# Moving attention probabilities in two halves, with gathers and an output read placed elsewhere

**Profile.** How to read it: one execution, slowest core, us unless ns; L and a number is a source line. 1 busy time by engine, 2 the same in 40 slices (tenths; PEclk the granted TensorE clock), 3 DMA queues, 4 the chain that set the end, 5 groups by cost and what they waited for, 6 DMA issues and landing times. The chain is left out here.

```text
span 1853.6 us, 35163 instructions
## 1 busy us (share of the span) xinstructions
PE 1677.3 (90%) x10658; PEld 1220.3 (66%) x10658; DVE 1367.5 (74%) x4454; ACT 1145.6 (62%) x3232; POOL 568.5 (31%) x866
## 2 busy tenths in 40 slices
PE   4599999999999999999999799999997767999887
PEld 3477777777777777766666467777675335887444
DVE  2688888888888887634324488888886889998786
ACT  1455555555555555522222388888997877886897
POOL 6322232222222222120000333333332413443454
PEclk9799999999999999999999899999999888999999
DMA  8667666666666666450000000000000000000011
GB/s 178 146 208 211 184 185 187 187 188 189 190 188 184 185 184 188 130 192 0 1 1 1 1 2 0 0 0 0 0 0 1 1 1 1 1 1 1 18 35 41
DMA packets 63871, 158.00 MB, mean 85 GB/s; under 512 B 8208, under 2 KB 21008, under 8 KB 55568
## 3 DMA queue, kind: packets, MB, share of 16 engines
q1 hardware_dynamic: 62224, 152.57, 27.7%
q0 software_dynamic: 1536, 4.20, 1.6%
HBM read 87.53 MB, written 69.21 MB: 85 GB/s over the span
## 5 line engine op out<-in xcount | busy, mean ns | idle before, releaser
L561 ACT ACTIVATE t_pr<-t_sm,t_nmx 128x256 f32<-128x256 f32 x512 | 253.3, 496 | 107.8 <-DVE t_nmx L414 107.8
L414 DVE CUSTOM_DVE_ANT_0 t_sm<-t_ring,t_mask 128x256 f32<-128x256 f32 x512 | 181.6, 421 | 128.2 <-PE t_ring L316 112.1
L294 PE MATMUL t_ring<-t_xT,t_wqk 128*128 128x256 f32 x1024 | 233.4, 381 | 0.8 <-ACT t_xT L578 0.8
L294 PEld LDWEIGHTS t_ring<-t_xT,t_wqk 128*128 128x128 f32 x1024 | 195.8, 191 | 27.7 <-ACT t_xT L578 1.1
L432 DVE TENSOR_SCALAR t_pr<-t_pr,t_rsu 128x256 f32<-128x256 f32 x512 | 156.6, 379 | 0.0
L570 ACT ACTIVATE t_at<-t_ring,t_bv 128x256 f32<-128x256 f32 x128 | 53.7, 471 | 163.3 <-PE t_ring L347 163.3
L316 PE MATMUL t_ring<-t_qk 64*128 64x256 f32 x1024 | 129.6, 393 | 27.3 <-DVE t_qk L422 25.2
L994 ACT ACTIVATE m_hid<-m_psH,m_bias 128x512 f32<-128x512 f32 x64 | 44.0, 688 | 175.5 <-PE m_psH L915 175.5
L443 DVE STREAM_TRANSPOSE t_st<-t_pr 128x1024 f32<-128x1024 f32 x124 | 146.7, 1221 | 0.0
L1742 ACT ACTIVATE r_pr<-r_sm,r_nmx 128x256 f32<-128x256 f32 x256 | 130.4, 509 | 14.6 <-DVE r_nmx L1616 14.6
L316 PEld LDWEIGHTS t_ring<-t_qk 64*128 64x128 f32 x1024 | 95.0, 189 | 60.5 <-issue 26.3
(11 more groups left out here) (315 smaller groups left out, 3935.6 us busy)
## 6 DMA issues: line engine op xcount, KB each, us to landing
t_blocks<-t_st SPq DMA_DIRECT2D x248, 256.0 KB, 4.1
t_pT<-t_blocks SPq DMA_DIRECT2D x62, 1024.0 KB, 4.8
out_dram<-b_res SPq DMA_DIRECT2D x16, 256.0 KB, 2.1
t_tokb<-in_tok_x_dram SPq DMA_DIRECT2D x16, 128.0 KB, 4.8
m_w<-in_mlp_W_dram SPq DMA_DIRECT2D x2, 1024.0 KB, 8.0
m_braw<-in_ter_w_dram SPq DMA_DIRECT2D x2, 1024.0 KB, 12.1
t_wqk<-in_tok_Wq_dram SPq DMA_DIRECT2D x4, 256.0 KB, 4.2
t_wqk<-in_tok_Wk_dram SPq DMA_DIRECT2D x4, 256.0 KB, 4.8
```

The lines of the kernel that those rows point to most:

```text
L294: m = pe.matmul(out[:, i * T:(i + 1) * T], wqk[:, u, j, k, i * P:(i + 1) * P], xT[:, k, :], start=(k == 0), stop=(k == KB - 1))
L414: m = dve.tensor_tensor_reduce(sm[:, i, j, :], ps_in[:, t * T:(t + 1) * T], mask[:, par, t, :], -1.0, UNSET, ALU.add, ALU.min, nmx[:, i, j ...
L561: m = nc.scalar.activation(pr[:, par, i, j, :], sm[:, i, j, :], ACT.Exp, bias=nmx[:, i, j:j + 1], scale=-1.0, accum_out=su[:, par, i, j:j ...
```

**Timings so far.**

| what | value |
| --- | --- |
| median of three runs | 1855.66 us |
| the profiled execution's own time | 1855.42 us |
| its span | 1853.6 us |
| TensorE matmul busy | 1677.3 us (90%) |
| VectorE busy | 1367.5 us (74%) |
| ScalarE busy | 1145.6 us (62%) |
| GpSimd busy | 568.5 us (31%) |
| DMA queue q1, share of 16 engines | 27.7% |

**Computes.**

```python
x = emb[tokens] + pos_emb[jnp.arange(s)][None, :, :]
x = layer_norm(x, ln1_g, ln1_b)
Q = (x @ Wq + bq).reshape(b, s, N_HEADS, D_HEAD).transpose(0, 2, 1, 3)
K = (x @ Wk + bk).reshape(b, s, N_HEADS, D_HEAD).transpose(0, 2, 1, 3)
V = (x @ Wv + bv).reshape(b, s, N_HEADS, D_HEAD).transpose(0, 2, 1, 3)
logits = jnp.einsum('bnsd,bntd->bnst', Q, K) / math.sqrt(D_HEAD)
logits = logits + causal[None, None, :, :] + pad_mask[:, None, None, :]
probs = jax.nn.softmax(logits, axis=-1)
attn = jnp.einsum('bnst,bntd->bnsd', probs, V)
attn = attn.transpose(0, 2, 1, 3).reshape(b, s, N_HEADS * D_HEAD)
attn_out = attn @ Wo + bo
x = x + layer_norm(attn_out, ln2_g, ln2_b)
```

**Modification.** Three things are changed, all in `token_attention`. The tiles `st`, `pT` and the DRAM buffer `blocks` get a leading dimension of two, for the two pairs of heads of a step; each half is written (four writes) as soon as its own transpose is done, read back on its own, and `pv` waits for each half ahead of its matmuls. The gathers of row 1 go ahead of the first row's norm; those of rows 2 to 7 come after the masks of row 1, those of rows 8 to 15 after its affine part. The sum of `psO` with the output bias becomes `tail_read` and is done in step 2 of the next row, no longer in step 3 with the statistics. (`pt_evac` indexes `pT` accordingly.)

```diff
@@ -136,7 +136,7 @@
         b2 = sb("b2", [P, D], F32)
         bo = sb("bo", [P, D], F32)
         tokb = sb("tokb", [P, 2, T], I32)
-        pT = sb("pT", [P, 2, QB, NT, 2 * P], F32)
+        pT = sb("pT", [P, 2, 2, QB, NT, P], F32)
         pads = sb("pads", [P, T], F32)
         causal = sb("causal", [P, NT, T], F32)
         mask = sb("mask", [P, 2, NT, T], F32)
@@ -153,7 +153,7 @@
         sm = sb("sm", [P, 2, HP * NT, T], F32)
         nmx = sb("nmx", [P, 2, HP * NT], F32)
         pr = sb("pr", [P, 2, 2, HP * NT, T], F32)
-        st = sb("st", [P, 2, QB, NT, 2 * P], F32)
+        st = sb("st", [P, 2, 2, QB, NT, P], F32)
         su = sb("su", [P, 2, 2, HP * NT], F32)
         rsu = sb("rsu", [P, 2, HP * NT], F32)
         at = sb("at", [P, 2, T], F32)
@@ -179,9 +179,9 @@
         d_prep, d_tail, pads_ready, p_prep, p_tail = (s_(n) for n in ("d_prep", "d_tail", "pads_ready", "p_prep", "p_tail"))
         row_loaded = [s_(f"row_loaded{i}") for i in range(2)]
         xe_ready, turned = s_("xe_ready"), s_("turned")
-        moved = [s_(f"moved{u}") for u in range(DOUBLES)]
-        parted = [s_(f"parted{u}") for u in range(DOUBLES)]
-        blocks = nc.dram_tensor("t_blocks", (2, QB, 32, QB, NT * 2 * P), F32, kind="Internal").ap()
+        moved = [s_(f"moved{i}") for i in range(2)]
+        parted = [s_(f"parted{i}") for i in range(2)]
+        blocks = nc.dram_tensor("t_blocks", (2, 2, QB, 32, QB, NT * P), F32, kind="Internal").ap()
         d_passed, p_passed = s_("d_passed"), s_("p_passed")
         seam1, seam2 = s_("p_eps1"), s_("p_eps2")
 
@@ -241,16 +241,18 @@
             def moves(s):
 
                 u, par = s % DOUBLES, s % 2
-                sp.wait_ge(turned, 2 * s + 2)
+                for i in range(2):
+                    sp.wait_ge(turned, 2 * s + i + 1)
+                    for g in range(QB):
+                        sp.dma_start(blocks[par, i, :, :, g, :].rearrange("j b c -> b j c"),
+                                     st[g * 32:(g + 1) * 32, par, i, :, :, :].rearrange("p j k c -> p j (k c)")).then_inc(parted[i], 16)
                 if s > 1:
                     bank, n = booked("PV%d" % u, s // DOUBLES)
                     sp.wait_ge(full[bank], n)
-                for g in range(QB):
-                    sp.dma_start(blocks[par, :, :, g, :].rearrange("j b c -> b j c"),
-                                 st[g * 32:(g + 1) * 32, par, :, :, :].rearrange("p j k c -> p j (k c)")).then_inc(parted[u], 16)
-                sp.wait_ge(parted[u], 16 * QB * (s // DOUBLES + 1))
-                sp.dma_start(pT[:, par, :, :, :].rearrange("p g k c -> p (g k c)"),
-                             blocks[par].rearrange("j b g c -> (j b) (g c)")).then_inc(moved[u], 16)
+                for i in range(2):
+                    sp.wait_ge(parted[i], 16 * QB * (s + 1))
+                    sp.dma_start(pT[:, par, i, :, :, :].rearrange("p g k c -> p (g k c)"),
+                                 blocks[par, i].rearrange("j b g c -> (j b) (g c)")).then_inc(moved[i], 16)
 
             for s in range(B * DOUBLES - 2):
                 moves(s)
@@ -338,14 +340,16 @@
                     for i in range(2 * HP):
                         settled("T%d.%d" % (turned_by[1], i), turned_by[0])
                 else:
-                    need(pe, moved[u], 16 * (b + 1))
+                    need(pe, moved[0], 16 * (b * DOUBLES + u + 1))
                 out, done = claim("PV%d" % at_step, turn)
                 for i in range(2):
+                    if i and not turned_by:
+                        need(pe, moved[1], 16 * (b * DOUBLES + u + 1))
                     for k in range(NT):
                         for h in range(HP):
                             c = i * P + h * DH
                             m = pe.matmul(out[h * DH:(h + 1) * DH, i * T:(i + 1) * T], vs[:, u, k, c:c + DH],
-                                          pT[:, u % 2, :, k, c:c + DH].rearrange("p g (t a) -> p t g a", a=32),
+                                          pT[:, u % 2, i, :, k, h * DH:(h + 1) * DH].rearrange("p g (t a) -> p t g a", a=32),
                                           start=(k == 0), stop=(k == NT - 1), skip_group_check=True)
                 m.then_inc(done, 1)
 
@@ -436,11 +440,12 @@
 
                 s, par = b * DOUBLES + u, u % 2
                 if not isinstance(b, int) or s > 1:
-                    inside, v = two_before(b, u)
-                    need(dve, moved[v], 16 * (inside + 1))
+                    for i in range(2):
+                        need(dve, moved[i], 16 * (s - 1))
+                        carried(dve, d_passed)
                 for i in range(2):
                     dve.wait_ge(pn_ready, 2 * s + i + 1)
-                    dve.transpose(st[:, par, :, :, i * P:(i + 1) * P].rearrange("p j k (h a) -> p h j k a", a=32),
+                    dve.transpose(st[:, par, i, :, :, :].rearrange("p j k (h a) -> p h j k a", a=32),
                                   pr[:, par, i, :, :].rearrange("p h (j b k) -> p (h j) k b", b=32, k=NT)).then_inc(turned, 1)
 
             def prep_stats(b):
@@ -463,14 +468,18 @@
                                           ALU.subtract, ALU.mult)
                 m.then_inc(xn_ready, 1)
 
-            def tail_stats(b):
+            def tail_read(b):
 
                 need(dve, wo_done, b + 1)
                 need(dve, res_ready, b)
                 for t in range(NT):
                     m = dve.tensor_tensor(ao[:, t, :], psO[:, t * D:(t + 1) * D], bo[:, :], ALU.add)
                 m.then_inc(ao_read, 1)
+
+            def tail_stats(b):
+
                 dve.wait_ge(ao_read, b + 1)
+                carried(dve, d_passed)
                 for t in range(NT):
                     m = dve.bn_stats(st2[:, t, :], ao[:, t, :])
                 m.then_inc(d_tail, 1)
@@ -505,6 +514,8 @@
                         q_evac(u + 1, b, u)
                     elif not final:
                         q_evac(0, b, u)
+                    if u == 2 and not first:
+                        tail_read(b - 1)
                     if u == 0 and not final:
                         prep_stats(b + 1)
                     if u == 1 and not final:
@@ -539,6 +550,7 @@
             dve.wait_ge(pn_ready, 2 * (B * DOUBLES - 1))
             normalise(B * DOUBLES - 1, 1)
             lead()
+            tail_read(B - 1)
             tail_stats(B - 1)
             tail_norm(B - 1)
 
@@ -580,9 +592,8 @@
             def pt_evac(par, turn, at_step):
                 for i in range(2):
                     for h in range(HP):
-                        c = i * P + h * DH
                         ps_in, done = emptied("T%d.%d" % (at_step, 2 * i + h), turn)
-                        nc.scalar.activation(pT[:, par, :, :, c:c + DH].rearrange("p g k c -> p (g k) c"),
+                        nc.scalar.activation(pT[:, par, i, :, :, h * DH:(h + 1) * DH].rearrange("p g k c -> p (g k) c"),
                                              ps_in[:, :].rearrange("p (c d) -> p c d", d=DH), ACT.Copy).then_inc(done, 1)
 
             def v_evac(b, u):
@@ -682,6 +693,11 @@
                 carried(pool, p_passed)
                 pool.tensor_tensor(xe[:, :, :], H[:, bass.ts(b, NT), :], pos[:, :, :], ALU.add).then_inc(xe_ready, 1)
 
+            def gather(t, done):
+                pool.indirect_dma_start(out=H[:, t, :], out_offset=None, in_=a["emb"],
+                                        in_offset=bass.IndirectOffsetOnAxis(ap=index[:, t:t + 1], axis=0)
+                                        ).then_inc(done, 16)
+
             def batch(b, par, first, final):
                 if not final:
                     if first:
@@ -689,11 +705,16 @@
                     positions(b + 1)
                     rstd(b + 1, var1, mv1, rs1, seam1, rstd1)
                     masks(b + 1, 1 - par, (b + 1) * 8 + (16 if par else 8))
+                    if first:
+                        for t in range(2 * NT, TILES // 2):
+                            gather(t, gathered)
                     prep_affine(b + 1)
                 if not first:
                     rstd(b - 1, var2, mv2, rs2, seam2, rstd2)
                     tail_affine(b - 1)
                 else:
+                    for t in range(TILES // 2, TILES):
+                        gather(t, gathered)
                     pool.wait_ge(gathered, 16 * (TILES - 2 * NT))
 
             pool.memset(ident[:, :], 0.0)
@@ -707,20 +728,13 @@
             pool.wait_ge(consts, 2)
             pool.wait_ge(indexed, 1)
 
-            def gather(t, done):
-                pool.indirect_dma_start(out=H[:, t, :], out_offset=None, in_=a["emb"],
-                                        in_offset=bass.IndirectOffsetOnAxis(ap=index[:, t:t + 1], axis=0)
-                                        ).then_inc(done, 16)
-
             for t in range(NT):
                 gather(t, gathered0)
+            for t in range(NT, 2 * NT):
+                gather(t, gathered1)
```

(4 more changed lines are left out.)

**Forecast.** TensorE was taken to bound the token attention, the first 850 us or so, so only its waits could go: 21.5 + 8 + 4.5 = 34 us off 1855.7 gave 1822 us, range 1812 to 1835.

**Effect.** Change in run time: -1.6%.

The changed kernel takes 1824.83 us (median of 4 runs, 1824.32 to 1826.03) against 1855.92 us for the kernel before in the same comparison: a ratio of 0.9837, 95% interval 0.9821 to 0.9852, or 31.1 us less. The profiled execution's span is 1823.3 us.

What follows compares the result with a forecast made beforehand.

Steps and rivals of the forecast that it cites:

- 21.5 us from the stall at the start: Start: the 25.2 us wait behind DVE's query copy mostly goes, VectorE going on at about 32 us; 21.5 us off.
- 8 us from the earlier read of psO: Token attention: reading psO a step early uses idle VectorE time and removes most of 9.2 us of TensorE waits; 8 us.
- 4.5 us from the moves in halves: Token attention: moving probabilities in halves takes 4.5 of the 8.9 us that TensorE waits for them.
- the recorded idle time is the most that such waits can give: Token attention, first 850 us or so: TensorE binds, so the change can give at most what its short waits hold.
- the step that took only 2 us off for the last sixteen gathers: Start: last 16 gathers land at about 78 us, row 2's statistics want them at 75 us; 2 us taken off.
- The eight writes were costed at 0.67 us each: Moves in halves: eight writes at 0.67 us each take 5.4 us to issue.
- The second half was put at about where the whole had landed: Moves in halves: second half lands about where the whole did, and is wanted 1 us later.
- The way to the other side: Moves: halves occupy transfer engines like wholes, landing 1 to 1.5 us late in 62 steps; 1897 us; slower 0.06.

**Why the prediction held in its sum and missed in its terms.**

The prediction said 1822 us (1812 to 1835), as 34 us off in three terms: 21.5 us from the stall at the start, 8 us from the earlier read of psO, 4.5 us from the moves in halves. Measured were 1824.83 us and 31.1 us off. That the sum held is luck: one term was too large by about 14 us and the others too small by about 12 us. Each change by itself, in the kernel before (1856.69 us), took off 3.9 us (the gathers), 11.7 us (the read) and 12.9 us (the halves).

Below, a step is four heads of one row of tokens, counted through from 0 to 63, four to a row, and kernels are compared by when TensorE starts the scores of a step.

**The main cause of the gain.** Two small waits that came back in every row of tokens went away, worth 24.1 us of the 31.1 us by the starts of the scores from step 7 to step 63. They are the wait for VectorE's read of `psO` and the wait for the probabilities on their way through DRAM. With the earlier read of psO alone the kernel took 1844.98 us instead of 1856.69 us; with the halved moves alone it took 1843.76 us. The rest, 7.2 us, is what is left of the stall's 22.2 us. TensorE is busy nearly without a gap in this stretch, so each wait that goes shows in the end. The prediction held that the recorded idle time is the most that such waits can give, 9.2 us and 8.9 us, 18.1 us together; that premise failed, as the 24.1 us show.

**The stall at the start.** The cause was read rightly: GpSimd issued 30 gathers ahead of the position sum of row 1, VectorE stood for 24.46 us behind it and TensorE behind VectorE. With the sum put ahead, the scores of step 2 came 22.2 us sooner. What failed is the step that took only 2 us off for the last sixteen gathers. It asked when they would have landed (at 78 us) and when VectorE would want row 2 for its statistics (at 75 us). VectorE did wait 2.1 us there, but by luck: the sum of row 2 waited 9.5 us for the last gathers, which were there at 85.8 us, and VectorE wanted the row only at 85.0 us, since the steps had slipped as well. The step did not ask what the gathers would run beside. Before, GpSimd issued the gathers from 17.6 to about 55 us, ahead of the first move through DRAM, and from about 41 us TensorE stood anyway; after, they run beside the first moves on the same 16 DMA engines. From 37 to 62 us a half's write takes 4.6 us to land instead of 2.3, its read back 7.6 us instead of 4.2, and TensorE waits at the values products up to 3.8 us at a time and loses clock besides. Of the 22.2 us, 15 were lost again by step 6. The changed kernel without the gathers of rows 2 to 15 was 24.2 us ahead at step 7 and took 1808.50 us; with all gathers, but twelve of them moved to where GpSimd was idle, ahead of the first move, it took 1814.62 us. With the gathers moved and nothing else, the kernel took 1852.76 us instead of 1856.69 us (ten executions, 1847.70 to 1858.93 us).

**The earlier read.** The mechanism was right: the addition falls into idle time of VectorE (the distance from scores to scores of its new step stays at 10.92 us), and the 9.2 us of waits go. The size was off: 8 us predicted, 11.7 us measured alone. The sum counted the idle time that the rows record. From scores to scores the step with the wait took 12.21 us and takes 11.31 us without it, 0.90 us, where the row records 0.66 us of idle time. Each of these waits costs TensorE about a third more than its record. The timeline before has one:

```profile
402.73 1.59 PEld L358 LDWEIGHTS t_psO<-t_wo,t_at 128*128 128x128 f32 x8 [1.02 <-issue]
402.76 1.97 PE L358 MATMUL t_psO<-t_wo,t_at 128*128 128x256 f32 x8 [0.66 <-DVE t_ao L471]
```

The weight loads (PEld) stood for 1.02 us, longer than the matmuls, and the eight matmuls took 1.97 us where the same eight took 1.89 us without a wait. That these two make up the difference is argued, not shown.

**The halves.** 4.5 us predicted, 12.9 us measured alone. Two things were mis-sized, in the timelines of one step before and one after. The eight writes were costed at 0.67 us each, 5.4 us, from four writes of twice the size in 2.69 us; they took 3.75 us. The second half was put at about where the whole had landed. The whole was read back 5.9 us after the transposes' end and landed 4.8 us later, at 10.7 us, and the product started at 11.0 us; the first read of a half is issued 2.8 us after that end, the second 2.1 us later, and it lands in 4.2 us, at 9.1 us. So not half of these waits went but all of them. They too were worth more than their record, though by less: in one step a wait of 0.46 us made the distance from scores to scores 11.45 us instead of 10.92 us, 0.53 us more. In rows 3 to 15 the two distances of each row that held them fell from 11.24 and 11.36 us to 10.92 us, 0.76 us per row, and row 2 gained 1.7 us.

**The two together.** Between steps 7 and 63 the read alone gained 11.1 us and the halves alone 11.7 us, and both together 24.1 us, 1.4 us more than the sum (before rounding). This fits with the waits: the earlier read alone let TensorE reach a product sooner than its move, and the wait there grew from 8.9 to 10.7 us; the halves take just that wait away.

**The way to the other side.** The prediction's rival, 1897 us because half-sized pieces would keep the DMA engines as long as whole ones, did not come about. A write of half the size lands in 2.3 us instead of 4.1 us, a read back in 4.2 us instead of 4.8 us, and the share of queue q1 over the whole span is 27.9% after and 27.7% before, though its packets went from 62224 to 106864.

**What to carry to other kernels.**

When a stall is taken away, look at what ran during it. Work that held up nothing else while TensorE stood, here DMA traffic of gathers, will run beside something else afterwards, and the gain has to be costed with both together; here the better place for such work was where its issuer was idle and no transfer that TensorE waits for was under way. On an engine without gaps, take the gain of a removed wait from the distance between two equal events with and without it, not from the idle time that the wait's row records. A transfer in two halves paid here because the first half could be written while the second was still being transposed, and the smaller pieces landed sooner, so that even the second half was there before TensorE wanted the first.

**What the runs showed of the hardware that was not expected.**

Gathers hold the DMA engines about 2.2 times as long per byte as the moves do. Two stretches, one of the kernel before and one of the changed kernel (columns: stretch, then busy us of TensorE, its weight loads, VectorE, ScalarE and GpSimd; granted clock; DMA share; GB/s):

```profile
33.00:44.00 11.00, 7.38 (x40) 6.15 (x40) 0.00 (x0) 0.50 (x2) 8.26 (x10) 1.00 0.82 104
```

```profile
104.00:115.00 11.00, 11.00 (x68) 8.57 (x64) 8.86 (x32) 6.21 (x21) 2.62 (x4) 1.00 0.68 195
```

In the first, where nearly all traffic is gathers, the DMA engines are busy 82% of the time for 104 GB/s, about the rate at which GpSimd issues them (128 KB each 1.25 us); in the second, where nearly all traffic is moves, 68% for 195 GB/s. From 37 to 62 us of the changed kernel the 641 packets of the gathers (1.78 MB) took 45.3% of 16 engines, 0.28 us each (0.453 x 25 x 16 / 641), and the 2365 of queue q1, nearly all moves (2.95 MB), 34.5%, 0.058 us each; that is 0.10 and 0.047 us per KB. So 12 or 16 gathers of 128 KB, 1.5 or 2 MB and no more than the 2 MB that one step's moves write and read, are enough to fill the engines. The Trainium skill, "DMA: Bandwidth & Descriptors", section "Issuing engines are not separate DMA queues", says that DMAs of the scalar, sync and gpsimd engines run on the same 16 DMA engines and interleave; the landing times above agree. Why a gather's packet takes that long was not tried.
